# Softmax denominators gathered to 128x32, inverted once, and spread back through HBM, in a fused cross-attention and feed-forward kernel

## What was changed

One DMA reads a single denominator row of each head pair position (partitions 1, 33, 65, 97 of attn_raw) and lays the 4 x 1024 values out as 128x32. VectorE inverts this tile once. SyncE stores it to a scratch buffer in HBM, and two loads spread it over the 16 partitions of each head into recip (128x512). The spread is issued after the q_rows transfers of part 0 where stage A runs in the same step, and at once otherwise. GpSimd multiplies numer by recip as before by denom.

```diff
@@ -140,7 +140,9 @@
         max_rows = sb("max_rows", [3 * HEADS, S], bf16)
         probs = sb("probs", [P, HEADS, S])
         attn_raw = sb("attn_raw", [P, QUADS, T])
-        numer, denom = sb("numer", [P, KT, T]), sb("denom", [P, KT, T])
+        numer, recip = sb("numer", [P, KT, T]), sb("recip", [P, KT, T])
+        denom_flat, recip_flat = sb("denom_flat", [P, P // KT // HH * QUADS]), sb("recip_flat", [P, P // KT // HH * QUADS])
+        recip_hbm = nc.dram_tensor("recip_hbm", (4, 1, QUADS, T), fp32, kind="Internal").ap()
 
         attn_hi, attn_lo = sb("attn_hi", [P, KT, T], f32r), sb("attn_lo", [P, KT, T], f32r)
         x_res, x2 = sb("x_res", [P, GB, E]), sb("x2", [P, GB, E])
@@ -181,7 +183,8 @@
 
         scores_mm, max_done, max_split, maxT_mm, max_rows_done = sem("scores_mm"), sem("max_done"), sem("max_split"), sem("maxT_mm"), sem("max_rows_done")
         max_rows_in, shifted_mm, probs_done, attn_mm, attn_out = sem("max_rows_in"), sem("shifted_mm"), sem("probs_done"), sem("attn_mm"), sem("attn_out")
-        packed = sem("packed")
+        packed, denom_packed = sem("packed"), sem("denom_packed")
+        recip_stored, recip_loaded = sem("recip_stored"), sem("recip_loaded")
 
         recip_done, attn_norm, attn_split, o_mm = sem("recip_done"), sem("attn_norm"), sem("attn_split"), sem("o_mm")
         res_bias, x2_done, x2_bias_done = sem("res_bias"), sem("x2_done"), sem("x2_bias_done")
@@ -267,6 +270,18 @@
                 sp.dma_start(t[:, 0, :], v.to_broadcast((P, E))).then_inc(consts_loaded, 16)
             load_weights("wv", "wo")
 
+            def recips_store(st):
+                alone(sp, sp_passed, recip_done, st.count("C", 1, 1))
+                alone(sp, sp_passed, recip_loaded, st.count("C", 32, 0))
+                sp.dma_start(recip_hbm, recip_flat[:, :]).then_inc(recip_stored, 16)
+
+            def recips_spread(st):
+                alone(sp, sp_passed, recip_stored, st.count("C", 16, 16))
+                alone(sp, sp_passed, attn_norm, st.count("C", 1, 0))
+                for h in range(KT):
+                    sp.dma_start(recip[h::KT, :, :],
+                                 recip_hbm[:, :, h * KT:(h + 1) * KT, :].to_broadcast((4, D, KT, T))).then_inc(recip_loaded, 16)
+
             def run_step(st):
                 if st.has("N") and (st.in_loop or st.k > 0):
                     load_group(st)
@@ -279,8 +294,9 @@
 
                     alone(sp, sp_passed, attn_out, st.count("C", GB, GB))
                     alone(sp, sp_passed, attn_split, st.count("C", 2, 0))
-                    for half, dst in ((0, numer), (1, denom)):
-                        sp.dma_start(dst[:, :, :], attn_raw[half::2, :, :]).then_inc(packed, 16)
+                    alone(sp, sp_passed, recip_done, st.count("C", 1, 0))
+                    sp.dma_start(denom_flat[:, :], attn_raw[1::32, :, :]).then_inc(denom_packed, 16)
+                    sp.dma_start(numer[:, :, :], attn_raw[0::2, :, :]).then_inc(packed, 16)
                 if st.has("F"):
                     alone(sp, sp_passed, y_done, st.count("F", 1, 1))
                     sp.dma_start(out_g[st.group("F")], x2_bias[st.parity("F")][:, :, :]).then_inc(out_stored[st.parity("F")], 16)
@@ -294,6 +310,11 @@
                         sp.wait_ge(q_rows_set, st.k)
                     sp.dma_start(k_rows[par][ROWS_PRODUCTS:ROWS_MASK, :, :],
                                  mask_parts[:, :].unsqueeze(1).to_broadcast((3, HEADS, T))).then_inc(k_rows_in[par], 16)
+                if st.has("C"):
+                    recips_store(st)
+                    if not st.has("A"):
+                        recips_spread(st)
+                if st.has("A"):
 
                     for which, rows, parts, rows_in, hi_done, split in (
                             (0, q_rows, q_parts, q_rows_in, q_hi_done, q_split), (1, k_rows, k_parts, k_rows_in, k_hi_done, k_split)):
@@ -305,6 +326,8 @@
                             for n in [n for n, pair in enumerate(PAIRS) if pair[which] == part]:
                                 sp.dma_start(rows[par][n:ROWS_PRODUCTS:len(PAIRS), :, :].rearrange("d h t -> d (h t)"),
                                              parts[:, part, :, :].rearrange("p a t -> p (a t)")).then_inc(rows_in[par], 16)
+                            if which == 0 and part == 0 and st.has("C"):
+                                recips_spread(st)
 
             over_steps(sp, run_step)
             for stored in out_stored:
@@ -352,8 +375,9 @@
                     if st.k > LAG["A"]:
                         split_in_three(st, k_hi_done, k_split, k_parts, k_rest)
                 if st.has("C"):
-                    alone(pool, pool_passed, recip_done, st.count("C", 2, 2))
-                    nc.gpsimd.tensor_tensor(numer[:, :, :], numer[:, :, :], denom[:, :, :], ALU.mult).then_inc(attn_norm, 1)
+                    alone(pool, pool_passed, packed, st.count("C", 16, 16))
+                    alone(pool, pool_passed, recip_loaded, st.count("C", 32, 32))
+                    nc.gpsimd.tensor_tensor(numer[:, :, :], numer[:, :, :], recip[:, :, :], ALU.mult).then_inc(attn_norm, 1)
                     alone(pool, pool_passed, attn_norm, st.count("C", 1, 1))
                     alone(pool, pool_passed, o_mm, st.count("C", 1, 0))
                     nc.gpsimd.tensor_scalar(attn_hi[:, :, :], numer[:, :, :], 1.0, 1.0, ALU.mult,
@@ -422,7 +446,8 @@
                 def attn_evac(stage, j):
                     alone(act, act_passed, attn_mm, st.count(stage, GB, j + 1))
                     if j == 0:
-                        alone(act, act_passed, packed, st.count("B", 32, 0))
+                        alone(act, act_passed, packed, st.count("B", 16, 0))
+                        alone(act, act_passed, denom_packed, st.count("B", 16, 0))
                     nc.scalar.activation(attn_raw[:, :, j * S:(j + 1) * S], attn_ps[:, :, :], ACT.Copy).then_inc(attn_out, 1)
 
                 def hidden(i):
@@ -603,9 +628,10 @@
                     dve.wait_ge(k_split, 2)
                     nc.vector.tensor_tensor(k_parts[:, 2, :, :], k_rest[:, :, :], k_parts[:, 1, :, :], ALU.subtract).then_inc(k_split, 1)
 
-                def reciprocals(tile):
-                    alone(dve, dve_passed, packed, st.count("C", 32, 32))
-                    nc.vector.reciprocal(denom[:, tile, :], denom[:, tile, :]).then_inc(recip_done, 1)
+                def reciprocals():
+                    alone(dve, dve_passed, denom_packed, st.count("C", 16, 16))
+                    alone(dve, dve_passed, recip_stored, st.count("C", 16, 0))
+                    nc.vector.reciprocal(recip_flat[:, :], denom_flat[:, :]).then_inc(recip_done, 1)
 
                 def values_out():
                     if st.k <= LAG["A"] + 1:
@@ -631,8 +657,8 @@
                     nc.vector.tensor_tensor(y[:, :, :], BANK_OF["f"][:, :, :], y[:, :, :], ALU.add).then_inc(y_done, 1)
                 if st.has("A"):
                     mask_out()
-                if st.has("C") and st.has("A"):
-                    reciprocals(0)
+                if st.has("C"):
+                    reciprocals()
                 if st.has("G"):
                     transposed_lo("G", "x2T", x2T_hi, x2T_lo, x2T_hi_done, x2T_lo_done)
                 if st.k == LAG["A"]:
@@ -644,10 +670,6 @@
                     keys_out()
                 if st.k == LAG["A"]:
                     first_keys_split()
-                if st.has("C"):
-                    if not st.has("A"):
-                        reciprocals(0)
-                    reciprocals(1)
                 if st.has("N"):
                     par = st.parity("N")
                     alone(dve, dve_passed, x_loaded[par], st.count_alternate("N", 16, 16))
```

## The program it belongs to

```python
# x, ctx: (64, 128, 256) float32; 16 heads of dimension 16; feed-forward width 1024
v, k, q = ctx @ Wv + bv, ctx @ Wk + bk, layernorm(x) @ Wq + bq      # split into heads
energy = where(mask == 0, -1e20, einsum('nqhd,nkhd->nhqk', q, k))
attn = softmax(energy / sqrt(16), axis=3)
x = x + einsum('nhqk,nkhd->nqhd', attn, v) @ Wo + bo
x = x + relu(layernorm(x) @ W1 + b1) @ W2 + b2
```

## The kernel as it stood

| what | value |
|---|---|
| median time | 893.86 us |
| profiled execution, its own time | 900.64 us |
| its span | 898.8 us |
| mean granted TensorE clock, share of full speed | 0.973 |
| busy: TensorE, VectorE, ScalarE, GpSimd | 817.1, 781.8, 461.5, 503.6 us |
| reciprocals (L608, 128x256) | 64 of 1737 ns on average, 111.0 us |
| one step: start of xnT_lo (L565) to its next start | 499.86 to 525.97 us, 26.11 us |
| issue to landing of numer, denom copies (256 KB each) | 2.4 us |
| DMA share of the 16 engines, 400 to 600 us | 0.43 |

### Profiler output for the unedited kernel

How to read it: one execution, slowest core, us unless ns; L and a number is a source line. 1 busy time by engine, 2 the same in 40 slices (tenths; PEclk the granted TensorE clock), 3 DMA queues, 4 the chain that set the end, 5 groups by cost and what they waited for, 6 DMA issues and landing times.

```text
span 898.8 us, 27292 instructions
## 1 busy us (share of the span) xinstructions
PE 817.1 (91%) x9024; PEld 766.9 (85%) x9024; DVE 781.8 (87%) x1358; ACT 461.5 (51%) x839; POOL 503.6 (56%) x490
## 2 busy tenths in 40 slices
PE   4577999999999999999999999999999999999886
PEld 3467998889888888988888899888889988889886
DVE  6856999999999999999999999999999999998663
ACT  4233555565545556554555555456555544655442
POOL 5444576655556666555666655566565556655230
PEclk9677999999999999999999999999999999999999
DMA  7443444443334444334444433344443334434110
GB/s 244 132 132 97 139 137 127 138 145 110 116 123 135 125 136 145 111 117 120 135 125 136 147 113 115 118 135 125 136 148 114 115 117 134 125 107 121 48 49 24
DMA packets 106494, 110.41 MB, mean 123 GB/s; under 512 B 13664, under 2 KB 93408, under 8 KB 106208
## 3 DMA queue, kind: packets, MB, share of 16 engines
q1 hardware_dynamic: 103200, 109.23, 40.6%
q10 hardware_dynamic: 3264, 0.79, 0.4%
HBM read 32.91 MB, written 8.39 MB: 46 GB/s over the span
## 4 chain that ended last, share of the span: by engine, by line
PE 70%; DVE 14%; issue 6%; ACT 3%; DMA 1%; POOL 1%; DVEq 1%; ACTq 0%; POOLq 0%; SPq 0%
PE bank_A L693 23%; PE bank_B L693 16%; PE scores L707 12%; PE bank_C L693 10%; DVE hid_lo L570 6%; PE attn_ps L744 5%; DVE minus_max L550 4%; PE bank_C L754 2%; PE bank_A L754 1%; ACT hid L434 1%; DVE max_parts L555 1%; ACT hid_hi L441 1%; DMA q_rows<-max_rows 1%; PE attn_ps L725 1%; DMA denom<-attn_raw 1%
## 5 line engine op out<-in xcount | busy, mean ns | idle before, releaser
L419 ACT ACTIVATE probs<-scores 128x1024 f32<-128x1024 f32 x128 | 127.2, 1021 | 122.6 <-PE scores L707 122.6
L550 DVE TENSOR_REDUCE minus_max<-scores 128x8 f32<-128x1024 f32 x128 | 150.4, 1215 | 17.0 <-PE scores L707 16.2
L693 PE MATMUL bank_A<-w_hi,hid_lo 128*128 128x256 f32 x512 | 150.5, 294 | 8.8 <-DVE hid_lo L570 8.7
L570 DVE TENSOR_TENSOR hid_lo<-hid,hid_hi 128x512 fp32r<-128x512 f32 x128 | 143.4, 1155 | 9.2 <-ACT hid_hi L441 9.1
L693 PE MATMUL bank_A<-w_lo,hid_hi 128*128 128x256 f32 x512 | 143.0, 279 | 0.0
L693 PE MATMUL bank_A<-w_hi,hid_hi 128*128 128x256 f32 x512 | 142.9, 279 | 0.0
L337 POOL TENSOR_TENSOR q_rest<-q_rest,q_parts 128x512 f32<-128x512 f32 x32 | 37.4, 1170 | 185.1 <-ACT q_parts L460 185.1
L608 DVE RECIPROCAL denom<-denom 128x256 f32<-128x256 f32 x64 | 111.0, 1737 | 3.7 <-DMA denom<-attn_raw 3.7
L693 PEld LDWEIGHTS bank_A<-w_hi,hid_lo 128*128 128x128 f32 x512 | 96.1, 188 | 14.5 <-ACT hid L434 10.9
L693 PEld LDWEIGHTS bank_A<-w_lo,hid_hi 128*128 128x128 f32 x512 | 96.4, 188 | 0.0
L693 PEld LDWEIGHTS bank_A<-w_hi,hid_hi 128*128 128x128 f32 x512 | 96.0, 188 | 0.0
(11 more groups left out here) (115 smaller groups left out, 2550.5 us busy)
## 6 DMA issues: line engine op xcount, KB each, us to landing
q_rows<-q_parts SPq DMA_DIRECT2D x192, 128.0 KB, 2.4
k_rows<-k_parts SPq DMA_DIRECT2D x192, 128.0 KB
x_in<-in_x SPq DMA_DIRECT2D x32, 256.0 KB, 2.7
ctx_in<-in_ctx_t SPq DMA_DIRECT2D x32, 256.0 KB, 2.9
x_res<-in_x SPq DMA_DIRECT2D x32, 256.0 KB, 2.7
numer<-attn_raw SPq DMA_DIRECT2D x32, 256.0 KB, 2.4
denom<-attn_raw SPq DMA_DIRECT2D x32, 256.0 KB, 2.4
out<-x_bias SPq DMA_DIRECT2D x32, 256.0 KB, 2.2
```

Source lines behind the costliest of these rows:

```text
L419: nc.scalar.activation(probs[:, half * 8:half * 8 + 8, :], scores[half][:, :, :], ACT.Exp, scale=SCORE_SCALE).then_inc(probs_done, 1)
L550: nc.vector.tensor_reduce(minus_max[:, half * 8:half * 8 + 8], scores[half][:, :, :], axis=AX.X, op=ALU.max, negate=True).then_inc(max_don ...
L570: nc.vector.tensor_tensor(hid_lo[:, 2 * i:2 * i + 2, :], hid[i % 3][:, :, :], hid_hi[:, 2 * i:2 * i + 2, :].bitcast(fp32), ALU.subtract).t ...
L693: ins = nc.tensor.matmul(out_ap, lhs(a, k), rhs(b, k), start=first and n == 0, stop=last and n == len(runs) - 1)
```

## Measured

Slower: a run takes 4.0% more time than it did.

The changed kernel took 930.3 us (median, 928.7 to 932.5) against 893.96 us of the kernel before on the same chip: a ratio of 1.0397, 95% interval 1.0353 to 1.0441. It is 4% slower.

The account below looks back on a forecast made before the run. The prediction took VectorE to set the pace, with TensorE 5% behind as the floor. From 893.9 us it took off 21 us for 28 full steps and added 4 us for the ends: 877 us, range 860 to 894.

Parts of the forecast that it names:

- the spread follows and lands near 510.2, before GpSimd's product at 511.24: Steady step: after q_rows part 0 is issued, the two spreading loads land near 510.2 us, before GpSimd multiplies at 511.24.
- 2.4 us for the landing: HBM trip of the reciprocals: the store and each of two spreading loads take about 2.4 us to landing.
- a slack of 1.0 us: GpSimd's product in the steady step: reciprocals land near 510.2 us, the product needs them at 511.24.
- The gain of 0.75 us a step: Steady part: less VectorE work shortens each of 28 full steps by 0.75 us, 21 us in all.
- VectorE is therefore the engine that sets the pace now: Steady part: VectorE, 184.79 of 200 us busy, causes TensorE's 1.3 us idle a step; TensorE is the floor, 5% behind.
- where 0.5 was forecast: VectorE's second maxima in a step: wait for scores only, starting at about 508.5 instead of 509.05, some 0.5 us earlier.
- this wait the prediction had let vanish: TensorE's wait for hid_lo in the steady step: 0.25 us a step, expected to go.
- The way to be slower that the prediction named: Spread lands some 3 us late behind queued transfers; product and output projection slip 0.5 us a step, about 908 us; slower by over 1%: 0.11.
- The later q_rows and k_rows: SyncE's later transfers in a step: go out some 1.2 us later, not needed before the next step's scores.
- The ends of the pipeline: Start and last steps, where little covers the added trips of 2.4 us: some 4 us longer in all.

## Review

### Why the prediction was wrong

**The main cause.** The prediction put the time at 877 us and the kernel took 930.3. The loss is GpSimd's wait for the two loads that bring the reciprocals back from HBM. With all transfers made but GpSimd not waiting for them, the kernel took 895.9 us, and the kernel before, timed beside it, 898.4; with the same bytes loaded by four loads whose outermost dimension is 16 instead of two whose outermost dimension is 4, it took 902.5 us. The traces read as four DMA engines for a load of the change and 16 for one of the others: a load of the change had four packets of 4 B and five semaphore records, one of the others 16 of each, and from the start of its issue the second load of a step took 4.8 us to land, a load of the other form 2.3 us (median). That the wait is the loss, and that the form of the loads makes the wait, is shown. The other form also has smaller loads that write neighbouring partitions. No run took these apart, but in the same trace 256 KB from HBM, and 128 KB from SBUF into every sixth partition, land in 2.6 us, which speaks for the count of engines.

**The step that failed first: "the spread follows and lands near 510.2, before GpSimd's product at 511.24".** It took 2.4 us for the landing, from copies of the kernel before that have 64 or 128 partitions outermost, and counted them from the end of the issue, though the 2.4 us are counted from its start. The loads were issued when it said, within 0.2 us. From the end of the issue they needed 4.4 us (4.8 from its start). GpSimd was ready for the product 1.1 and 2.3 us before the data came in two neighbouring steps, 1.5 us on average. The prediction had a slack of 1.0 us there and put a spread of unlike shape on the time of others. The transfers ahead in the queue were not the reason: with the loads issued before the q_rows transfers (the high part of q, copied into the layout for the scores) they still took 4.4 us, and the kernel 920.8.

**The gain of 0.75 us a step that failed too.** It rested on "VectorE is therefore the engine that sets the pace now". With VectorE's reciprocal made small, and nothing else changed but which denominators are inverted, the kernel gained 0.23%, 2 us, not 21. The maxima did start earlier against the scores, by 0.4 us where 0.5 was forecast, and TensorE's wait for max_parts, the split maxima, fell by 1.5 us in 200; its wait for hid_lo (the low part of the hidden activations, made by VectorE) rose by 1.3 us, and this wait the prediction had let vanish. The hid_lo that TensorE waits for ran beside GpSimd's attn_lo (the low part of the divided attention result) and ended 0.55 us behind it, 1.79 us long instead of 0.69, so its end was set by GpSimd. With GpSimd's product 0.67 us shorter and VectorE left fully loaded, the kernel took 878.1 us against 897.1, and a step 25.51 us for 26.16. The pace of the step was set by a loop that runs from q_parts through GpSimd's chain (splits, product, attn_hi, attn_lo), over hid_lo to TensorE, and back. In four kernels with different work on VectorE and GpSimd the end of attn_lo and the start of TensorE's second product were 0.69 to 0.70 us apart, and from the end of attn_lo to the next q_parts it was 14.7 to 14.8 us (medians).

**So both errors have one root.** The prediction read the pace off VectorE's full load, and had no term for the chain of GpSimd (56% busy). The wait that it took for excluded, behind a slack of 1.0 us, fell on the engine whose chain was the loop: an average wait of 1.5 us a step gave a step of 27.24 us for 26.16.

**The way to be slower that the prediction named** was of the right kind, a spread that lands late and moves GpSimd's product and the output projection. It was sized at 0.5 us a step and 908 us, for a cause (transfers ahead in the queue) that the earlier issue shows to matter little; measured are 1.08 us a step. The later q_rows and k_rows, as forecast, cost nothing that could be measured. The ends of the pipeline were sized at 4 us. The kernel whose loads have 16 copies outermost, in which GpSimd does not wait in the steady part, stays 6.6 us above the one without the wait, so that term was of the right size and somewhat low.

### What to carry to other kernels

Before taking work from an engine that is full, ask what ends last at the wait that it is blamed for. Here it was an instruction of VectorE that GpSimd held, and 3 us off VectorE bought 2 us in 896 while 0.67 us off a GpSimd at 56% bought 19. A transfer's time is read from rows of the same shape, not only of the same size: for a broadcast, look at the outermost dimension of its source and count the small packets of a lone transfer (here 4 outermost, four small packets and 4.8 us to landing, against 16, sixteen and 2.3 us). Where a result must make a trip through memory, find the consumer's place in the loop first: here 1.5 us of waiting in it cost 1.08 us a step, though the engine that waited was half idle.

### What was not expected of the hardware

- Instructions of VectorE took longer beside two-input ones of GpSimd's: hid_lo 1.79 us instead of 0.69 beside attn_lo, a subtraction of 16 columns 1.15 us instead of 0.17 beside the product. A cast of 16 columns, with one input, did too: 0.84 us beside GpSimd's product in the kernel before (at 511.72), 0.17 us in the one with the short reciprocal, where it began 0.03 us ahead of the product (at 507.44). GpSimd's attn_lo did not suffer as much: 1.66 us at most and 1.27 at least in the kernel before.
- A load of 128 KB with four packets of 4 B landed 4.8 us after the start of its issue in the steady part and 4.5 us with nothing beside it; loads of 64 KB with sixteen took 2.3 us (median), and one of 256 KB, x_in, 2.6 us.
- The reciprocal of 128x32 took 0.33 us, where the proportion to the 128x256 form (1.74 us) is 0.22.
